# A gated two-layer cross-attention network: first queries taken apart, context loads issued by ScalarE, keys stacked without a trip through HBM

### What does this kernel compute?

```python
x = x + tanh(g_xattn[0]) * xattn0(layernorm(x), ctx, ctx)   # 16 heads of 64, with biases
x = x + tanh(g_ffn[0])   * ffn0(layernorm(x))               # 8 experts of 512, each takes the top 224 of all tokens, gelu
x = x + tanh(g_xattn[1]) * xattn1(layernorm(x), ctx, mask)  # 16 heads of 8, masked keys
x = x + tanh(g_ffn[1])   * ffn1(layernorm(x))               # 8 experts of 256, top 2 of each token, silu

def xattn0(Q, K, V):
    q, k, v = heads(Q @ Wq + bq), heads(K @ Wk + bk), heads(V @ Wv + bv)
    attn = softmax(q @ k.T / sqrt(64))
    return merge(attn @ v) @ Wo + bo
```

### What was edited?

Four things. (1) The start: the load of Wq and Wk is cut in two, ScalarE's square root table is touched early, VectorE normalises x ahead of the bias columns, and the queries of the first batch alone (56 columns a head) come first, in two groups of eight heads that are added to their bias in SBUF; the other seven batches of the first half (392 columns a head) follow, heads 0 to 9 before the second tile's scores, 10 to 15 between later ones. (2) The row constants are made right after the first batch's queries, and are used ahead of the second tile's scores. (3) Context loads from batch 2 on are issued by ScalarE, after a tile's high half, one step later in the batch (two for the rows). (4) The stacked keys are copied by 48 SBUF-to-SBUF DMAs of 16 rows x 3000 B, three a step, at most two steps under way, in place of the store to HBM and the six loads; the second layer's expert weights V1 and V2 are issued behind them.

```diff
-FIRST_HEADS = 11
+FIRST = 2
+BEFORE_SECOND_TILE = 10
+REST_AT = {-2: (12, 13), -1: (14, 15)}
...
-CT_LOAD, CX_LOAD = (-2, -1, 0), (2, 3, 4)
+CT_LOAD, CX_LOAD = (-1, 0, 1), (4, 5, 6)
...
         def query_bank(k):
-            return bank((6, 7, 0, 1)[k % 4] if k < H else SLOT, HALF)
+            if k >= H:
+                return bank(SLOT, HALF)
+            return bank((6, 7, 0, 1)[k % 4] if k < BEFORE_SECOND_TILE else 6 + k % 2, HALF - NQ)
+
+        def first_part(t, i):
+            return t[:, HALF * i:HALF * (i + 1)]
...
         def head_view(a, h, half):
             v = qo[:, a, :].rearrange("c (b h q) -> c b h q", h=H, q=NQ)
-            return v[:, 8 * half:8 * half + 8, h, :]
+            return v[:, 8 * half + (half == 0):8 * half + 8, h, :]
...
+        def load_cT(issuer, b, k):
+            part = slice(LOW_T * k, LOW_T * (k + 1))
+            issuer.dma_start(cT_mem[:, b % 2, part], ctx_T[b][:, part]).then_inc(sem(f"ld_cT{b % 2}{k}"), 16)
+
+        def load_cx(issuer, b, k):
+            part = slice(LOW_X * k, LOW_X * (k + 1))
+            issuer.dma_start(cx_float(b % 2)[:, part], ctx_rows[b][:, part]).then_inc(sem(f"ld_cx{b % 2}{k}"), 16)
...
             sp.dma_start(xr[:, :, :], x_rows).then_inc(sem("ld_xr"), 16)
-            sp.dma_start(work[:, 0:2048], w_fold[:, 0:2048]).then_inc(sem("ld_qk"), 16)
+            for k in range(2):
+                sp.dma_start(work[:, 0:2048].rearrange("p (w n) -> p w n", w=2)[:, :, 512 * k:512 * (k + 1)],
+                             w_fold[:, 0:2048].rearrange("p (w n) -> p w n", w=2)[:, :, 512 * k:512 * (k + 1)]
+                             ).then_inc(sem(f"ld_qk{k}"), 16)
...
+            sp.wait_ge(sem("q_lo"), FIRST)
             sp.dma_start(xT[:, :], x_T).then_inc(sem("ld_x"), 16)
...
                 sp.dma_start_transpose(turned[tau % RING][:, 0], prob_rows[tau % RING][0]).then_inc(sem(f"turned_hi{tau % RING}"), 16)
                 sp.wait_ge(sem("p_lo"), tau + 1)
                 sp.dma_start_transpose(turned[tau % RING][:, 1], prob_rows[tau % RING][1]).then_inc(sem(f"turned_lo{tau % RING}"), 16)
-                piece = low_piece(tau, CT_LOAD)
-                if piece:
-
-                    b, k = piece
-                    if b > 1:
-                        sp.wait_ge(sem("sc_mm"), BT * (b - 1))
-                        load_cT(b, k)
-                piece = low_piece(tau, CX_LOAD)
-                if piece:
-
-                    b, k = piece
-                    if b > 1:
-                        sp.wait_ge(sem("pv_mm"), BT * (b - 1))
-                        load_cx(b, k)
...
-            sp.wait_ge(sem("kv_lo"), 6)
-            for a in range(2):
-                sp.dma_start(k_dram[:, :, a, :], kT[a]).then_inc(sem("k_out"), 16)
-            sp.wait_ge(sem("k_out"), 32)
             sp.wait_ge(sem("ks_mask"), OWN_B * T1)
-            for a in range(OWN_B):
-                for r0, part in zip(STACK, (0, 0, 1)):
-                    sp.dma_start(ks[r0:r0 + W1T, a, :, :],
-                                 k_dram[:, a, part, :].rearrange("(j d) n -> d j n", d=W1T)).then_inc(sem("ks"), 16)
+            for b in range(OWN_B):
+                sp.wait_ge(sem("kv_lo"), 3 * (b + 1))
+                for j in range(T1):
+                    tau = T1 * b + j
+                    if tau >= KEY_SEMS:
+                        sp.wait_ge(sem(f"key_rows{tau % KEY_SEMS}"), 16 * len(STACK) * (tau // KEY_SEMS))
+                    for r0, part in zip(STACK, (0, 0, 1)):
+                        sp.dma_start(ks[r0:r0 + W1T, b, j, :], kT[part][W1T * j:W1T * (j + 1), b, :]
+                                     ).then_inc(sem(f"key_rows{tau % KEY_SEMS}"), 16)
+            for k in range(KEY_SEMS):
+                sp.wait_ge(sem(f"key_rows{k}"), 16 * len(STACK) * (STEPS1 // KEY_SEMS))
             sp.dma_start(V1, V1_d).then_inc(sem("ld_V1"), 16)
             sp.dma_start(V2, V2_d).then_inc(sem("ld_V2"), 16)
...
-            pe.wait_ge(sem("ld_qk"), 16)
             for g in range(4):
+                if g % 2 == 0:
+                    pe.wait_ge(sem(f"ld_qk{g // 2}"), 16)
                 fold(g)
...
             biases(0)
+            biases(1)
+
+            def first_queries(i):
+
+                for h in range(8 * i, 8 * i + 8):
+                    last = three(pe, bank(6 + i)[:, NQ * (h % 8):NQ * (h % 8 + 1)], lambda a: Ms[:, a, h * C:(h + 1) * C],
+                                 lambda a: xn_s[:, a, 0:NQ])
+                last.then_inc(sem("q"), 1)
...
             def fold_query(k):
 
                 half, h = divmod(k, H)
-                if 4 <= k < H:
-                    pe.wait_ge(sem("q_lo"), k - 3)
+                if k < 2:
+                    pe.wait_ge(sem("q_lo"), k + 1)
+                elif 4 <= k < H:
+                    pe.wait_ge(sem("q_lo"), FIRST + k - (3 if k < BEFORE_SECOND_TILE else 1))
                 if k == 2:
                     pe.wait_ge(sem("xn_lo"), 2)
                 three(pe, query_bank(k), lambda a: Ms[:, a, h * C:(h + 1) * C],
-                      lambda a: xn_s[:, a, HALF * half:HALF * (half + 1)]).then_inc(sem("q"), 1)
+                      lambda a: xn_s[:, a, HALF * half + NQ * (half == 0):HALF * (half + 1)]).then_inc(sem("q"), 1)
 
             pe.wait_ge(sem("xn_lo"), 1)
             pe.wait_ge(sem("fold_lo"), 4)
-            for k in range(FIRST_HEADS):
+            first_queries(0)
+            biases_T(0)
+            biases_T(1)
+            first_queries(1)
+            pe.wait_ge(sem("bias_cols"), 2)
+            pe.wait_ge(sem("xn_f"), 2)
+            for half in range(2):
+                pe.matmul(bank(2 + half, HALF, H), U[:, :], half_of(xn, half), start=True, stop=True
+                          ).then_inc(sem("r_mm"), 1)
+            for k in range(4):
                 fold_query(k)
-                if k == 1:
-                    biases_T(0)
-                if k == 2:
-                    biases(1)
-                if k == 3:
-                    biases_T(1)
-                if k == 4:
-                    pe.wait_ge(sem("bias_cols"), 2)
-                    pe.wait_ge(sem("xn_f"), 2)
-                    for half in range(2):
-                        pe.matmul(bank(2 + half, HALF, H), U[:, :], half_of(xn, half), start=True, stop=True
-                                  ).then_inc(sem("r_mm"), 1)
...
-                        pe.wait_ge(sem("q_lo"), min(H, ceil_div(P * (t + 1), NQ)))
+                        pe.wait_ge(sem("q_lo"), ceil_div(P * (t + 1), HALF))
                     if tau == 0:
                         pe.wait_ge(sem("r_rows"), 2)
                     if tau == 1:
-                        pe.wait_ge(sem("q_lo"), H)
+                        pe.wait_ge(sem("q_lo"), FIRST + 8)
+                        pe.wait_ge(sem("rcol"), 1)
+                    if tau == BT:
+                        pe.wait_ge(sem("q_lo"), FIRST + H)
                     if tau >= 2:
                         pe.wait_ge(sem("exp_f"), tau - 1)
                     if b == NB // 2 and t == 0:
-                        pe.wait_ge(sem("q_lo"), 2 * H)
+                        pe.wait_ge(sem("q_lo"), FIRST + 2 * H)
...
             scores(0)
-            for k in range(FIRST_HEADS, H):
+            for k in range(4, BEFORE_SECOND_TILE):
                 fold_query(k)
-            pe.wait_ge(sem("q_lo"), H - 2)
             pe.wait_ge(sem("r_in"), 16)
-            pe.transpose(bank(7)[:, 0:TILES], rtile[:, :], ident[0:TILES, 0:TILES]).then_inc(sem("r_T"), 1)
+            pe.transpose(bank(2)[:, 0:TILES], rtile[:, :], ident[0:TILES, 0:TILES]).then_inc(sem("r_T"), 1)
             scores(1)
+            fold_query(BEFORE_SECOND_TILE)
+            fold_query(BEFORE_SECOND_TILE + 1)
...
+                for k in REST_AT.get(g, ()):
+                    fold_query(k)
...
             def tile_scores(tau):
                 j, b = tau % T1, tau // T1
+                pe.wait_ge(sem(f"key_rows{tau % KEY_SEMS}"), 16 * len(STACK) * (tau // KEY_SEMS + 1))
...
+            act.activation(tied[0:1, 0:1], eps_c[0:1, :], ACT.Sqrt)
...
-            act.wait_ge(sem("bias_cols"), 1)
-            for k in range(H):
+            for i in range(FIRST):
+                act.wait_ge(sem("q_sum"), i + 1)
+                act.activation(first_part(qo[:, 0], i), first_part(q_sum, i), ACT.Copy).then_inc(sem("q_hi"), 1)
+            for half in range(2):
+                act.wait_ge(sem("r_mm"), half + 1)
+                act.activation(half_of(rrow, half), bank(2 + half, HALF, H), ACT.Identity, bias=crow[:, :]
+                               ).then_inc(sem("r_rows"), 1)
+            for k in range(BEFORE_SECOND_TILE):
                 query_high(k)
-                if k == 4:
-                    for half in range(2):
-                        act.wait_ge(sem("r_mm"), half + 1)
-                        act.activation(half_of(rrow, half), bank(2 + half, HALF, H), ACT.Identity, bias=crow[:, :]
```

(97 more changed lines are left out.)

### What did one profiled run look like?

One profiled execution on the slowest core, in us unless ns is written; L12 is line 12 of the kernel. 1 busy time (PEld: TensorE's weight loads), 2 busy tenths in 40 slices (PEclk: granted clock), 3 DMA queues, 4 the chain that ended last, 5 costly groups with the idle time before them and its releaser, 6 DMA issues.

```text
span 717.7 us, 16759 instructions; the slowest of 8 cores (706.1 to 717.7 us)
## 1 busy us (share of the span) xinstructions
PE 650.3 (91%) x6739; PEld 487.4 (68%) x6739; DVE 459.8 (64%) x892; ACT 476.7 (66%) x639; POOL 503.8 (70%) x333
## 2 busy tenths in 40 slices
PE   5979899999999999989998898999999879399977
PEld 4446677776777687766766565877776768267877
DVE  5577666666666646646778555465667668489843
ACT  3597577777877667765877566677778776446541
POOL 7369589888887887976888788699977132258700
PEclk9999899999999999999999999999999989669988
DMA  8379899999999999999999999999999827910000
GB/s 255 98 162 223 171 218 229 207 227 177 236 196 240 216 214 205 206 212 215 203 240 223 225 236 191 234 204 241 222 242 197 203 74 146 207 39 3 2 1 4
DMA packets 369821, 129.96 MB, mean 181 GB/s; under 512 B 353760, under 2 KB 360016, under 8 KB 369232
## 3 DMA queue, kind: packets, MB, share of 16 engines
q1 hardware_dynamic: 369744, 128.89, 92.3%
HBM read 39.12 MB, written 1.65 MB: 57 GB/s over the span
## 4 chain that ended last, share of the span: by engine, by line
PE 58%; DMA 16%; DVE 10%; issue 6%; POOL 6%; SPq 2%; ACT 2%; POOLq 0%; DVEq 0%; ACTq 0%
PE ps L714 20%; PE ps L584 8%; PE ps L586 8%; PE ps L585 7%; DMA W<-work 4%; DMA W<-third_probabilities 4%; PE ps L917 3%; DMA queries_outputs<-k_rows 3%; DVE tile_score_maxima L1384 3%; PE ps L957 2%; POOL W L548 2%; PE ps L895 2%; DMA W<-W 2%; POOL third_probabilities L548 2%; PE ps L997 1%
## 5 line engine op out<-in xcount | busy, mean ns | idle before, releaser
L1384 DVE TENSOR_REDUCE tile_score_maxima<-ps 128x1 f32<-128x1500 f32 x112 | 192.5, 1719 | 146.3 <-PE ps L586 146.2
L714 PE MATMUL ps<-context_rows,W 128*128 128x128 bf16 (+1 forms) x2688 | 251.6, 220 | 12.3 <-DMA W<-third_probabilities 5.8
L714 PEld LDWEIGHTS ps<-context_rows,W 128*128 128x128 bf16 (+1 forms) x2688 | 211.9, 96 | 22.2 <-issue 18.0
L714 PE MATMUL ps<-context_rows_low,W 128*128 128x128 bf16 x1344 | 166.6, 219 | 0.0
L1067 ACT ACTIVATE work<-ps,minus_maxima 128x1500 f32<-128x1500 f32 x75 | 113.3, 1510 | 63.4 <-DVE minus_maxima L1387 63.4
L548 POOL TENSOR_TENSOR work<-work 128x1500 bf16<-128x1500 f32 x38 | 115.4, 3038 | 44.5 <-ACT work L1077 44.5
L548 POOL TENSOR_TENSOR third_probabilities<-third_probabilities 128x1500 bf16<-128x1500 f32 x37 | 112.5, 3042 | 36.7 <-ACT third_probabilities L1077 34.8
L714 PEld LDWEIGHTS ps<-context_rows_low,W 128*128 128x128 bf16 x1344 | 130.9, 97 | 5.7 <-issue 1.6
L584 PE MATMUL ps<-context_T,queries_outputs 128*128 128x500 bf16 x336 | 128.5, 383 | 4.5 <-ACT work L1067 2.6
L548 POOL TENSOR_TENSOR W<-work,x_rows 128x1500 bf16<-128x1500 f32 x37 | 112.5, 3041 | 24.3 <-ACT x_rows L1077 22.4
L586 PE MATMUL ps<-context_T,queries_outputs 128*128 128x500 bf16 x336 | 128.5, 382 | 0.0
(11 more groups left out here) (282 smaller groups left out, 965.2 us busy)
## 6 DMA issues: line engine op xcount, KB each, us to landing
context_rows<-in_ctx_rows SPq DMA_DIRECT2D x48, 256.0 KB, 4.1
context_T<-in_ctx_T SPq DMA_DIRECT2D x48, 250.0 KB, 3.9
W<-in_W SPq DMA_DIRECT2D x3, 768.0 KB, 6.0
queries_outputs<-k_rows SPq DMA_DIRECT2D x6, 375.0 KB, 15.0
M_N_split<-in_V SPq DMA_DIRECT2D x1, 2048.0 KB, 24.8
W<-in_W SPq DMA_DIRECT2D x5, 256.0 KB, 3.8
W<-work SPq DMA_TRANSPOSE x76, 4.5
W<-third_probabilities SPq DMA_TRANSPOSE x74, 4.4
```

The lines of the kernel that those rows point to most:

```text
L714: last = pe.matmul(outputs_of(tau), v[0:n, a, c, :], cx_part(b % 2, low, slice(C * c, C * (c + 1)))[0:n], start=a + c + low == 0, stop=a = ...
L1384: dve.tensor_reduce(m_raw[:, now], scores_of(tau), mybir.AxisListType.XY, ALU.max, negate=True).then_inc(sem("m_raw"), 1)
```

### How fast was the old version?

| | before |
|---|---|
| time, median of 2 runs | 717.09 us (715.68 to 718.49) |
| profiled execution | 719.42 us, span of its slowest core (core 4) 717.7 us |
| spans of cores 0 to 7 | 708.9, 708.7, 710.6, 708.0, 717.7, 716.3, 706.1, 708.2 us |
| busy: PE, PEld, DVE, ACT, POOL | 650.3 (91%), 487.4 (68%), 459.8 (64%), 476.7 (66%), 503.8 (70%) us |
| DMA | 129.96 MB, 369821 packets, of which 353760 under 512 B |
| exponential of a tile, its high half (ScalarE) | 1510 ns, 1454 ns |
| low half of a tile (GpSimd) | 3042 ns |
| maxima of a tile (VectorE) | 1719 ns |
| a context piece, from issue to landing | 3.9 us (transposed), 4.1 us (rows) |
| one DMA transpose, from issue to landing | 4.4 to 4.6 us |
| keys to HBM, and back into place | 5.1 and 7.1 us; 15.0 us (median of six) |

### What was predicted before the run?

TensorE was taken to bound the 112 tiles (91% busy), so only its idle time could be won: 717 - 3.5 (start) - 3 (tiles) - 5 (keys) = about 705.5 us; predicted 705.0 us, range 698 to 712.

### Did it help?

The kernel now needs 1.8% less time.

| | before | after |
|---|---|---|
| median time, same chip | 719.42 us | 707.24 us |
| ratio, 95% interval | | 0.9821 (0.9782 to 0.9859) |
| profiled execution, span of its slowest core | 719.42 us, 717.7 us (core 4) | 703.75 us, 701.7 us (core 6) |
| spans of the eight cores | 706.1 to 717.7 us | 695.8 to 701.7 us |

On 719.42 us the ratio is worth 12.9 us.

What follows compares the result with a forecast made beforehand.

Steps and rivals of the forecast that it cites:

- Start: Before the first output matmuls: split load and earlier normalisation about 2 us, first exponential some 5 us earlier, outputs 3 to 4 us.
- What gives it back: After the first exponential: high halves of heads 10 to 15, about 0.6 us each, fall into ScalarE's full stretch.
- Tiles: In the 112 tiles: context loads leave the transposes' queue, cutting TensorE's waits, 12.1 us on the slowest core, by 3 us.
- Keys: Before the first stacked scores: direct copies start near 582 us, need no HBM trip and are all in place, gaining 5 us.
- The way to the other side: Key copies slower than a 3.1 us step, or ScalarE's issues delaying exponentials: adds 5 to 15 us, ending near 722 us.

### Why was the prediction right in its sum, and where single steps missed?

The change took the kernel to 707.24 us, ratio 0.9821, where 705.0 us and a fall of about 12 us were forecast. The cause is three gains that add up, since each takes away idle time of TensorE, which is busy 91% of the span: on the slowest core of the two profiles its idle time fell from 67.4 to 55.1 us (717.7 less 650.3, 701.7 less 646.6). In the median core of these profiles the first outputs come 4.4 us earlier, the stretch up to the second attention's first scores is 4.4 us shorter, and the tiles are 2.2 us shorter. Each was tried alone: with the direct key copies alone the ratio was 0.9928, with the new start alone 0.9958, with the context loads on ScalarE alone 0.9955. Their product is 0.984, the whole change 0.982. The first is clear of 1; the other two by their intervals only just, or not quite. The span of the median core, a mean over 6 to 18 runs, says it better: 4.5, 4.2 and 1.6 us less with each alone, 10.3 us in sum, and 8.4 us less with all three. The forecast had 5, 3.5 and 3 us. That its total fits the slowest core's 12 to 13 us is in part luck. The terms give 8 to 10 us. The slowest core gained more than the median one (it lay 5.5 us behind it before the change and 3.7 us after), which no term stands for and no run explains, and the kernel before itself took 717.09, 717.61 and 719.42 us in three series.

- **Start.** Forecast: about 2 us from the split load and the earlier normalisation, the first exponential some 5 us earlier, and 3 to 4 us of it kept. Measured: undoing those pieces (with the early table touch) moved the first outputs from 43.73 to 45.36 us, 1.6 us (one execution each, on two chips). On the slowest cores of the two traces the first exponential came 8.2 us earlier, at 30.6 instead of 38.8 us. This head start was put too low: before, VectorE came to the first maximum only behind the low halves of all 16 heads of eight batches; now it needs the first batch's 56 columns a head and four heads of the rest. What gives it back was named in part and sized too low, 1 to 2 us where it was 2.9 us on these cores. ScalarE makes the high halves of two more heads' queries in each of the first three tiles, 0.94 us a tile, and two of these tiles stand in front of the first outputs. The other 1.0 us is a wait that the forecast didn't have: the first outputs wait for the low halves of all 16 heads, of which the last is ready at 43.22 us on the slowest core, and start there at 43.33 us. What was left, 4.4 us in these profiles and 3.4 us with the new start alone, is about the forecast.
- **What holds the first exponential now** is ScalarE: the high halves of ten heads' queries, of which the last two come late (their matmuls wait for a low half that VectorE makes behind the first maximum, at 26.77 us), and a table load of 1.28 us directly in front of it. The Trainium skill gives 1283 ns for such a load in "ScalarE: Activation LUTs", section "What ACT_TABLE_LOAD costs". The trace agrees.
- **Tiles.** Forecast: 3 us, from the waits for transposes, as the loads leave their queue while the bytes stay. Measured: 2.2 us in the median core of the two profiles, of which 1.35 us are waits for transposes, and from 522.38 to 515.55 us between the longest stretches of any core. The term was too large: with the loads on ScalarE alone the span of the median core fell by 1.6 us, little more than twice the error of that difference (0.7 us). In that kernel TensorE waited 3.80 us in the median core, against 6.20 to 7.25 us in three kernels of the same series with the loads on SyncE. The transposes themselves didn't get faster; by the page of the profile they went from 4.4 to 4.6 us up to 4.8 to 5.4 us. What changed is that SyncE's queue stands ready: it waited 29.9 to 56.9 us a core for TensorE to use up the old tiles, before 10.9 to 24.5 us. TensorE's waits of up to 9.6 us a core stayed, so the queue was not their only cause. What else is stays open.
- **Keys.** Forecast: 5 us of TensorE's wait for the stacked keys, because the copies start as soon as the masks are laid and need no trip to HBM. Measured: with the direct copies alone the wait was gone on all eight cores and the median core 4.5 us faster. The first reason holds and the second doesn't. With the keys still stored to HBM and loaded back, but batch by batch and from about 573 us on core 0, no core waited for keys, and the stretch from the last output to the first stacked scores was 50.0 us, as with the direct copies (49.9 us), and not 54.3 us. The 48 copies take 33 us, from 571.2 to 604.5 us, longer than the 24 us of the six loads (from 600.07 us to the end of TensorE's wait for them at 623.87 us); they win because they start 12.3 us after the last output of the tiles (571.18 less 558.88 us), where the six loads were issued 30.7 us after it (600.07 less 569.42 us).
- **Sharing with the expert weights was not it.** Holding the 3 MB of V1 and V2 back until the six loads had landed left the ratio at 0.9991, and the loads still took 23.6 us, where they took 23.8 us beside these weights.
- **The way to the other side** (small copies slower than a step of 3.1 us, or exponentials held up by ScalarE's issues) didn't come: three copies are issued every 1.9 us, and all had landed before the first step. An issue took ScalarE 0.33 us (median of 84), where 0.5 us had been put. V1 and V2, issued at 604.5 us and first used some 75 us later, cost nothing: from the stacked scores to the end it took 93.2 us before and 93.0 us after.
- **The slowest core** sets the time. Before, TensorE waited 12.1 and 11.3 us for transposes on the two slowest cores and 2.1 to 7.7 us on the others; after, 6.8 us on the slowest, the most of any core. Which core that is changes from run to run; why it has more waits stays open.

### What carries over to other kernels?

When an engine is busy 90% of the time, look for the places where all of its work stands behind one late event, and ask what the first piece of work really needs: here one batch of sixteen, and one batch's keys. A transfer that is slow but starts early beats a faster one that starts late, so look for the earliest time at which its first part could go before looking at its route. Keep waits that belong to other buffers out of a queue that carries the critical transfers, and count what an early start pushes into the engine that is full next. When a piece of work is put off, look for old waits that still ask for all of it: here the first outputs wait for the last heads' queries, 1.0 us that the profile gives to nobody. Where the slowest of eight cores changes from run to run, compare the median core over all runs as well.

### What did the runs show of the hardware that was not expected?

- Six loads of 375 KB in rows of 3000 B, each to 16 partitions, took 23.6 us with nothing else issued beside them, some 97 GB/s for 2.30 MB, with the DMA engines fully busy (share 1.04 to 1.06 from 600 to 615 us); 48 copies of 46.9 KB inside SBUF landed 2.1 us after their issue, and their pace was that of the issue, 0.6 us each.
- Moving the loads to a second queue made the transposes slower to land (4.8 to 5.2 us by the page of the profile with that alone, 4.0 to 4.9 us in the three other kernels of its chip) and TensorE's waits for them shorter at once (3.80 us, against 6.20 to 7.25 us).
- TensorE's granted clock is at its lower level, 1.2 GHz, when the first stacked scores start: in the kernel after, TensorE was busy for 0.97 us of the 4 us from 600 us (granted 0.83) and for 1.74 us of the 4 us from 604 us (0.50). From there it stays low for as long when the wait ahead of the scores is 4.5 us shorter. The profile after, in windows of us (busy time of each engine with its instructions, the granted clock, DMA share, GB/s):

```profile
608.00:613.00 5.00, 4.64 (x23) 2.77 (x23) 4.43 (x11) 1.53 (x4) 0.00 (x0) 0.50 0.96 318
613.00:618.00 5.00, 4.00 (x25) 2.82 (x25) 4.56 (x9) 2.12 (x6) 2.15 (x3) 0.50 0.53 223
618.00:623.00 5.00, 5.00 (x36) 3.58 (x36) 3.96 (x12) 1.73 (x5) 2.15 (x3) 0.50 0.01 3
623.00:628.00 5.00, 5.00 (x67) 4.07 (x66) 4.50 (x9) 3.09 (x8) 2.92 (x4) 0.99 0.00 0
```

About 15 us pass at 0.50 after the first score at 608.04 us; before, it was 623.87 us, and the clock stood at 0.50 until 638 us and at 0.89 in the 5 us after. So this stage moved as a block, and removing the wait saved the wait alone.
